# Opening, banks and tail of a fused state-space and expert block: another order of the work, and the last element's expert bias added by VectorE

**Profile.** How to read it: one execution, slowest core, us unless ns; L and a number is a source line. 1 busy time by engine, 2 the same in 40 slices (tenths; PEclk the granted TensorE clock), 3 DMA queues, 4 the chain that set the end, 5 groups by cost and what they waited for, 6 DMA issues and landing times.

```text
span 209.6 us, 2992 instructions
## 1 busy us (share of the span) xinstructions
PE 175.4 (84%) x990; PEld 103.4 (49%) x990; DVE 168.4 (80%) x281; ACT 127.5 (61%) x283; POOL 120.4 (57%) x95
## 2 busy tenths in 40 slices
PE   8679999119936788887999997599999999899993
PEld 6238875004302123441556664165655666678782
DVE  0697289968999999969998996959988896687524
ACT  2547587997981752678477576537558663335442
POOL 0053225647791975996199999997969684200000
PEclk9966999757995755995899999979999999999999
DMA  6900033771341104050010303200000000001100
GB/s 199 331 2 3 25 100 91 203 287 53 100 109 41 50 0 103 0 150 0 3 50 3 102 0 93 60 0 0 0 3 0 2 0 5 0 25 61 64 28 25
DMA packets 17215, 12.43 MB, mean 59 GB/s; under 512 B 1736, under 2 KB 16560, under 8 KB 17072
## 3 DMA queue, kind: packets, MB, share of 16 engines
q1 hardware_dynamic: 15872, 11.14, 17.7%
q10 hardware_dynamic: 1328, 1.10, 1.7%
HBM read 8.03 MB, written 4.19 MB: 58 GB/s over the span
## 4 chain that ended last, share of the span: by engine, by line
PE 52%; DVE 16%; ACT 12%; issue 11%; POOL 7%; POOLq 1%; DVEq 0%; ACTq 0%
PE work L1059 17%; PE work L960 6%; DVE state L801 6%; PE y_ps L1018 5%; PE delta_ps L944 4%; POOL state L547 4%; PE du_ps L976 3%; PE delta_ps L976 3%; DVE du_ps L792 3%; ACT da L592 3%; PE work L1057 3%; ACT gate_z L605 2%; PE du_ps L979 2%; PE delta_ps L979 2%; PE y_ps L1016 2%
## 5 line engine op out<-in xcount | busy, mean ns | idle before, releaser
L547 POOL TENSOR_TENSOR state<-state,c_rep 128x1024 f32<-128x1024 f32 x31 | 72.9, 2355 | 24.2 <-DVE state L801 23.9
L801 DVE TENSOR_TENSOR_SCAN state<-da,du_ps 128x512 f32<-128x512 f32 x64 | 77.3, 1209 | 1.6 <-ACT da L592 1.6
L592 ACT ACTIVATE da<-delta_ps,a_neg 128x256 f32<-128x256 f32 x128 | 53.1, 471 | 22.3 <-PE delta_ps L976 18.4
L1059 PE MATMUL work<-ew,xnt 128*128 128x256 f32 x256 | 64.7, 382 | 0.0
L689 ACT ACTIVATE relus<-work,mask 128x256 f32<-128x256 f32 x64 | 30.3, 473 | 39.3 <-PE work L1059 37.8
L792 DVE TENSOR_TENSOR du_ps<-du_ps,b_rep 128x512 f32<-128x512 f32 x64 | 43.6, 681 | 11.4 <-PE du_ps L976 6.6
L1059 PEld LDWEIGHTS work<-ew,xnt 128*128 128x128 f32 x256 | 44.4, 194 | 8.6
L976 PE MATMUL du_ps<-stack,spread 96*128 96x512 bf16 x60 | 25.0, 416 | 19.0 <-DVE state L801 14.6
L976 PE MATMUL delta_ps<-stack,spread 96*128 96x512 bf16 x60 | 25.4, 424 | 2.8 <-ACT da L592 2.8
L1018 PE MATMUL y_ps<-state,gather 128*32 128x256 f32 x256 | 23.6, 451 | 0.0
L976 PEld LDWEIGHTS du_ps<-stack,spread 96*128 96x128 bf16 x60 | 6.1, 102 | 33.6 <-DVE state L801 16.4
(11 more groups left out here) (98 smaller groups left out, 196.9 us busy)
## 6 DMA issues: line engine op xcount, KB each, us to landing
turn<-parts SPq DMA_DIRECT2D x9, 256.0 KB, 2.6
stack<-turn SPq DMA_DIRECT2D x18, 128.0 KB, 2.9
ew<-ew_in SPq DMA_DIRECT2D x1, 2048.0 KB, 8.1
xs<-x_in ACTq DMA_DIRECT2D x1, 1024.0 KB, 8.7
out<-x SPq DMA_DIRECT2D x8, 128.0 KB, 1.8
turn<-parts SPq DMA_DIRECT2D x6, 128.0 KB, 1.9
stack<-turn SPq DMA_DIRECT2D x12, 64.0 KB, 2.0
ctx<-ctxt SPq DMA_DIRECT2D x2, 256.0 KB, 4.4
```

The costliest lines, as they stand in the source:

```text
L547: nc.gpsimd.tensor_tensor(strips, strips, c_wide, ALU.mult).then_inc(scaled, 1)
L592: ins = nc.scalar.activation(da[:, m % DA_RING, cols], delta_ps[:, m % 2, cols], ACT.Exp, scale=a_neg[:, at:at + 1])
L801: nc.vector.tensor_tensor_scan(state[:, m // NU % RING, cols], da[:, m % DA_RING, :], du_ps[:, m % DU_RING, :], 0.0, ALU.mult, ALU.add).th ...
L1059: ins = nc.tensor.matmul(ps, xnt[:, b, t, k, :], ew[:, k, cols], start=False, stop=(k == 1))
```

**Timings so far.**

| | before |
|---|---|
| time, median of 3 runs (lowest to highest) | 210.21 us (209.83 to 211.05) |
| the profiled execution: time, span | 211.42 us, 209.6 us |
| busy: PE, DVE, ACT, POOL | 175.4, 168.4, 127.5, 120.4 us |
| scan on DVE (L801), 64 times | 77.3 us, 1209 ns each |
| product with B on DVE (L792), 64 times | 43.6 us, 681 ns each |
| scaling by C on POOL (L547), 31 times | 72.9 us, 2355 ns each |
| expert units on PE: L1059 x256, L1057 x64 | 64.7 us, 17.8 us |
| chain that ended last: PE, DVE, ACT, issue, POOL | 52%, 16%, 12%, 11%, 7% |

**Task.**

```python
x1 = in_proj_w @ ctx; xc = causal_conv4(x1); u = silu(xc + conv_b)
dt_lo, B, C = split(x_proj_w @ u)
delta = softplus(dt_proj_w @ dt_lo + dt_proj_b); A = -exp(A_log)
state = state * exp(delta * A) + (delta * u) * B      # 256 channels x 16 states, over 256 steps
y = (sum_n state * C + D * u) * silu(layernorm(x))
x = x + tanh(g_xattn) * y
...
h = layernorm(x)
top2 = top_k(h @ gate_w + gate_b, 2)
out = relu(h @ expert_w[e] + expert_b[e])             # e in 0..7
x = x + tanh(g_ffn) * mean(out[top2])
```

**Modification.** The opening on ScalarE and VectorE is reordered: VectorE copies `dt_lo` of the first element between the taps of the second convolution, the activations of elements 2 and 3 move to the task `z_gates`, which moves from bank 3 to bank 4, and the statistics of x are split over the first scans. TensorE's filler products are 30, 30, 42 and 16 instead of 30, 50 and 30, and write another bank. In each bank the preparation of the next element stands last, some of its steps are one or two banks earlier or later, and the third element has eight expert units beside the scans instead of seven. GpSimd takes `low` ahead of the scaling by C. For 14 of the last element's 16 units TensorE leaves the bias out; VectorE adds it from rows that eight DMAs have copied to all partitions, ScalarE masks in place, and each unit is added to the result by itself (`onto`). The four `finish` tasks stand between these.

```diff
-PREPARE = (("dt_lo", -26), ("b_rep", -25), ("c_rep", -24), ("dt0", -22), ("dt1", -22), ("soft", -20), ("delta", -18),
-           ("high", -17), ("rest", -17), ("mid", -12), ("low", -9))
-PREPARE_1 = (("dt_lo", 0), ("b_rep", 0), ("c_rep", 1), ("dt0", 2), ("dt1", 2), ("soft", 2), ("delta", 4), ("high", 5),
-             ("rest", 5), ("mid", 7), ("low", 8))
+PREPARE = (
+    (("dt_lo", -16), ("b_rep", -16), ("c_rep", -15), ("dt0", -14), ("dt1", -14), ("soft", -14), ("delta", -12), ("high", -11), ("rest", -11), ("mid", -9), ("low", -8)),
+    (("dt_lo", -26), ("b_rep", -25), ("c_rep", -24), ("dt0", -22), ("dt1", -22), ("soft", -21), ("delta", -18), ("high", -17), ("rest", -17), ("mid", -12), ("low", -8)),
+    (("dt_lo", -26), ("b_rep", -25), ("c_rep", -24), ("dt0", -23), ("dt1", -22), ("soft", -20), ("delta", -18), ("high", -17), ("rest", -17), ("mid", -12), ("low", -10)),
+)
 BUSY_AHEAD = 30
-BUSY_BETWEEN = 50
-BUSY_THEN = 30
-
-Z_BANK = 3
-
-FINISH = (("gate", 4), ("yt", 5), ("residual", 6), ("normalize", 8), ("xt", 9), ("logits", 10), ("choose", 11))
-FINISH_2 = (("gate", 3), ("yt", 4), ("residual", 5), ("normalize", 7), ("xt", 8), ("logits", 9), ("choose", 10))
-UNITS_FROM = 14
-UNITS_IN = 13
-UNITS_FROM_2 = 11
-UNITS_IN_2 = 13
+BUSY_INPUT = 30
+BUSY_BETWEEN = 42
+BUSY_THEN = 16
+
+Z_BANK = 4
+
+FINISH = ((("gate", 4), ("yt", 5), ("residual", 6), ("normalize", 8), ("xt", 9), ("logits", 10), ("choose", 11)),
+          (("gate", 4), ("yt", 5), ("residual", 6), ("normalize", 7), ("xt", 8), ("logits", 9), ("choose", 10)),
+          (("gate", 3), ("yt", 4), ("residual", 5), ("normalize", 7), ("xt", 8), ("logits", 9), ("choose", 10)))
+UNITS_FROM = (14, 14, 10, 14)
+UNITS_IN = (15, 13, 12, 13)
+UNITS_LATE = (0, 0, 0, 0)
 FINISH_LAG = 4
 
-AHEAD = (("yt", 1), ("residual", 0), ("xt", 3), ("logits", 0), ("choose", 0))
+FINISH_BEHIND = (1, 2, 10, 11)
+AHEAD_OF_C = ('low',)
+
+AHEAD = (("yt", 1), ("residual", 0), ("xt", 3), ("logits", 1), ("choose", 0))
...
+def biased_by_vector(b, unit):
+
+    return b == NB - 1 and 0 < unit < UNITS - 1
...
-        for name, bank in PREPARE_1 if b == 1 else PREPARE:
-            at[(0 if b == 1 else banks * b) + bank].append((name, b))
...
+    for b in range(1, NB):
+        for name, bank in PREPARE[b - 1]:
+            at[banks * b + bank].append((name, b))
...
-    tail += left + finishes
+    tail += left
     for unit in range(UNITS):
-        tail += [("expert", b, unit)] + extra(b, unit)
+        tail.append(("expert", b, unit))
+        if unit in FINISH_BEHIND:
+            tail.append(finishes.pop(0))
+        if unit:
+            tail.append(("onto", b, unit - 1))
+    tail.append(("onto", b, UNITS - 1))
...
+            def repeat_bias():
+
+                sp.wait_ge(in_ready, H * NB // PAIR)
+                sp.wait_ge(u_done, NB)
+                sp.wait_ge(yz_done, 2)
+                for e in range(NE):
+                    row = eb_in.rearrange("(e q) j -> e (q j)", e=NE)[e:e + 1, :]
+                    sp.dma_start(bias_rows(e), row.broadcast_to([P, DI])).then_inc(ld_bias, 16)
...
-            pool.wait_ge(z_vars, 1)
-            nc.gpsimd.tensor_tensor(rstd[:], var_eps[:], v("power"), ALU.pow).then_inc(z_rstd, 1)
-            pool.wait_ge(z_rstd, 1)
-            nc.gpsimd.tensor_tensor(neg_mean_rstd[:], neg_mean[:], rstd[:], ALU.mult).then_inc(z_bias, 1)
...
+            pool.wait_ge(z_vars, 1)
+            nc.gpsimd.tensor_tensor(rstd[:], var_eps[:], v("power"), ALU.pow).then_inc(z_rstd, 1)
+            pool.wait_ge(z_rstd, 1)
+            nc.gpsimd.tensor_tensor(neg_mean_rstd[:], neg_mean[:], rstd[:], ALU.mult).then_inc(z_bias, 1)
...
+                    if task[0] in AHEAD_OF_C:
+                        run[task[0]](*task[1:])
...
                 nc.scalar.preload_act_table_set("silu_and_others")
+                activate_u(2)
+                activate_u(3)
                 act.wait_ge(z_bias, 1)
...
+                if biased_by_vector(b, unit):
+                    await_read(act, "expert", b, unit)
+                    relu = relus[:, tile % 2, e * DI:(e + 1) * DI]
+                    nc.scalar.activation(relu, relu, ACT.Relu, scale=mask[:, b, unit // NE, e:e + 1]).then_inc(masked, 1)
+                    return
...
-            run["dt_lo"](0)
-            activate_u(2)
-            activate_u(3)
...
+            def copy_dt_lo():
+
+                ps = await_slot(dve, "dt_lo", 0)
+                nc.vector.tensor_copy(dt_lo[:, 0, :], ps[0:DR, :]).then_inc(free_of("dt_lo", 0), 1)
...
+                    if lag == DC - 1 and between is not None:
+                        between()
...
+            def add_bias(b, unit):
+
+                if not biased_by_vector(b, unit):
+                    return
+                if unit == 1:
+                    dve.wait_ge(ld_bias, 16 * NE)
+                t, e = divmod(unit, NE)
+                ps = await_slot(dve, "expert", b, unit)
+                nc.vector.tensor_tensor(relu_of(b, t, e, e + 1), ps, bias_rows(e), ALU.add).then_inc(
+                    free_of("expert", b, unit), 1)
...
+            def onto(b, unit):
+
+                t, e = divmod(unit, NE)
+                await_relu(b, unit)
+                ins = nc.vector.scalar_tensor_tensor(out=x1[:, b, t, :], in0=relu_of(b, t, e, e + 1),
+                                                     scalar=half_tanh[:, 0:1], in1=x1[:, b, t, :],
+                                                     op0=ALU.mult, op1=ALU.add)
+                if e == NE - 1:
+                    ins.then_inc(res_done, 1)
+                else:
+                    link(ins)
...
+            def z_stats(first, end):
+
+                for t in range(first, end):
+                    last = nc.vector.bn_stats(stats[:, t, :], xs[:, t // H, t % H, :])
+                return last
+
+            def z_moments():
+
+                link(z_stats(5, NB * H))
+                for t in range(NB * H):
+                    last = nc.vector.bn_aggr(moments[:, t, :], stats[:, t, :])
+                link(last)
+                nc.vector.tensor_scalar(neg_mean[:], moments[:, :, 0], -1.0, None, ALU.mult)
+                nc.vector.tensor_scalar(var_eps[:], moments[:, :, 1], EPS, None, ALU.add).then_inc(z_vars, 1)
+
             convolve(0)
-            convolve(1)
+            convolve(1, copy_dt_lo)
 
             dve.wait_ge(ld_x, 16)
-            for t in range(NB * H):
-                last = nc.vector.bn_stats(stats[:, t, :], xs[:, t // H, t % H, :])
-            link(last)
-            for t in range(NB * H):
-                last = nc.vector.bn_aggr(moments[:, t, :], stats[:, t, :])
-            link(last)
-            nc.vector.tensor_scalar(neg_mean[:], moments[:, :, 0], -1.0, None, ALU.mult)
-            nc.vector.tensor_scalar(var_eps[:], moments[:, :, 1], EPS, None, ALU.add).then_inc(z_vars, 1)
             delta_of(0, 0)
+            z_stats(0, 3)
             dve.wait_ge(a_exped, 1)
             nc.vector.tensor_scalar(a_neg[:], a_exp[:], A_LEAST, -1.0, ALU.max, ALU.mult).then_inc(a_made, 1)
 
             dve.wait_ge(tanh_done, 1)
             link(nc.vector.tensor_scalar(half_tanh[:], tanh_g[:, 1:2], 0.5, None, ALU.mult))
             make_dbu(0)
...
+            z_stats(3, 5)
...
                         delta_of(0, 1)
+                        z_moments()
...
-                    nc.tensor.matmul(delta_ps[:, 0, 0:P], ones[:], ones[:], start=True, stop=True)
+                    nc.tensor.matmul(du_ps[:, DU_RING - 1, 0:P], ones[:], ones[:], start=True, stop=True)
...
-                nc.tensor.matmul(ps, ones[:], eb_rows[:, cols], start=True, stop=False)
+                rows = biased_by_vector(b, unit)
+                if not rows:
+                    nc.tensor.matmul(ps, ones[:], eb_rows[:, cols], start=True, stop=False)
                 for k in range(2):
-                    ins = nc.tensor.matmul(ps, xnt[:, b, t, k, :], ew[:, k, cols], start=False, stop=(k == 1))
+                    ins = nc.tensor.matmul(ps, xnt[:, b, t, k, :], ew[:, k, cols], start=(k == 0 and rows),
+                                           stop=(k == 1))
...
+            keep_busy(BUSY_INPUT)
             for name, b in FIRST:
                 run[name](b)
-                if name == "dt0":
-
-                    pe.wait_ge(conv_done, H * NB // PAIR)
+                if name == "dt1":
```

More of the change, by code:

```diff
@@ L74 @@
 FIRST = (("dt_lo", 0), ("b_rep", 0), ("dt0", 0), ("dt1", 0), ("c_rep", 0))
-PREPARE = (("dt_lo", -26), ("b_rep", -25), ("c_rep", -24), ("dt0", -22), ("dt1", -22), ("soft", -20), ("delta", -18),
-           ("high", -17), ("rest", -17), ("mid", -12), ("low", -9))
-PREPARE_1 = (("dt_lo", 0), ("b_rep", 0), ("c_rep", 1), ("dt0", 2), ("dt1", 2), ("soft", 2), ("delta", 4), ("high", 5),
-             ("rest", 5), ("mid", 7), ("low", 8))
-BUSY_AHEAD = 30
-BUSY_BETWEEN = 50
-BUSY_THEN = 30
-Z_BANK = 3
-FINISH = (("gate", 4), ("yt", 5), ("residual", 6), ("normalize", 8), ("xt", 9), ("logits", 10), ("choose", 11))
```

(73 more changed lines are left out.)

**After the run.** New time over old: 0.9626, so faster.

The changed kernel takes 203.73 us (median of 6 runs, 201.79 to 205.77) against 211.54 us of the kernel before (6 runs, 209.83 to 212.33). The ratio is 0.9626, with a 95% interval of 0.9569 to 0.9683: faster by 3.7%. The medians take every run, the ratios only the runs within 1.5% of the fastest of their kernel, which leaves out two of the changed kernel's six (205.33 and 205.77 us; the other four have a median of 203.1 us). The two profiled executions have spans of 209.6 and 201.9 us, 7.7 us apart, and both took within 0.2 us of their kernel's median.

What follows compares the result with a forecast made beforehand. The prediction took VectorE's scans, 64 pairs of product and scan in order, to pace the kernel. From 210.2 us it took 1.0 (opening), 1.5 (gates) and 1.0 (tail), giving 206.7 us, range 203.2 to 209.8 us.

Steps and rivals of the forecast that it cites:

- The opening's first read: Opening: ScalarE's read of the first projected step, at 17.73 us, can start about 2.5 us earlier.
- The fillers: Opening: fewer filler matmuls follow ScalarE's first read; no size of its own given.
- the term: Opening: start about 2.5 us earlier, 1.5 us given back to the statistics of x, net 1.0 us won.
- The statistics between the scans: Opening: statistics of x (2.70 us for eight) stand partly between the first scans and give back 1.5 us.
- The gates one bank later: Gates: eight activations one bank later let one bank more be made ahead, worth up to 1.9 us; 1.5 us taken.
- Opening and gates together: First scans: the opening's net gain of 1.0 us and the gates' gain of 1.5 us.
- The order inside the later banks, and the low part ahead of the scaling on GpSimd, I count as nothing: Middle: task order inside the later banks and low ahead of GpSimd's scaling, counted as no gain.
- The bias by VectorE wins nothing: Tail: TensorE's unit falls from 0.97 to 0.86 us, but VectorE's work takes as much; no gain, perhaps 0.4 us cost.
- One unit of the third element fewer in the tail and one ahead of the logits: Tail: one third-element unit fewer there and one unit placed ahead of the logits win 1.4 us.

**Why the prediction came out right, and which step of it missed.**

Scans are counted from 0 to 63; the order and the banks of the middle are the order of tasks within one slice of the schedule (a bank, with one scan) and the choice of the slices in which they stand. "Low" is the last task that prepares the next element, 2.13 us on GpSimd; "the scaling" is GpSimd's product with C.

The kernel became 7.8 us faster (211.54 to 203.73 us by the medians, 7.7 us between the profiled spans), where 3.5 us were forecast. The measured time lies inside the range, 0.5 us above its lower end: the way was right, but less than half of the gain was foreseen, and that the range holds the rest is luck, as 3.4 us of it come from a part that was counted as nothing. The main cause of the outcome is two reorderings that take waits out of the stream of scans: with the opening put back alone the kernel took 206.1 us (against 203.7 us; its profiled span 4.4 us longer, in the longest of its four runs), and with the order and banks of the middle put back alone 207.2 us (3.2 us longer in the span). With the bias put back on TensorE alone it took 204.1 us (0.3 us longer). By the spans the three sum to 7.9 us, by the medians to 6.1 us, of 7.7 and 7.8 us measured; the runs of one kernel spread over 1 to 4 us, so the split is no closer than that.

- **The opening's first read** was forecast 2.5 us earlier, since ScalarE no longer does two activations ahead of it. It moved from 17.73 to 15.28 us. Right.
- **The fillers** were named and not sized. The first spread product had stood 2.5 us behind the finished values, behind 30 fillers; now it stands 0.9 us behind them. That is the 1.6 us that were missing from the term. They can't be had alone: the kernel before with just the new fillers took 216.2 us, against 212.2 us of the kernel before run with it, as TensorE then idled for 3.5 us and ran 42 fillers in 4.13 us at a granted clock of 0.58 instead of 2.52 us at 1.00. That start costs 0.9 us; the rest arose later, mostly where the granted clock was lower than before.
- **The statistics between the scans** were to give back 1.5 us; the distance from scan 0 to scan 1 grew by 2.0 us (3.55 to 5.54 us), and 0.4 us of it came back by scan 5. Right, within 0.1 us.
- **The gates one bank later** were to give 1.5 us. The distance from scan 5 to scan 6 fell from 3.41 to 1.71 us, by 1.7 us, of which 0.6 us was gone again by scan 8. Right in kind. Opening and gates together moved the scans by 3.6 us against 2.5 us forecast.
- **"The order inside the later banks, and the low part ahead of the scaling on GpSimd, I count as nothing"** is the step that failed. With order, banks and low as they were, the kernel took 3.4 us longer (207.2 against 203.7 us). Three things came out of it. First, low: put behind the scaling alone it left the time at 204.1 us, so for the change as it is the guess held within the spread. Second, the order isn't nothing: with the order alone put back the kernel took 212.7 us, 9.0 us more. With low behind the scaling as well it took 207.0 us. The difference, 5.7 us by these medians and 4.8 us between the profiled spans, is low running ahead of four small GpSimd operations that ScalarE's normalization waits for; the 3.3 us that are left stand ahead of scans 27 and 28, where a task that prepares the next element takes one of the two shared PSUM slots first, TensorE waits 1.60 us, and then works at a granted clock of 0.50 instead of 1.00. Third, the banks: with only the old banks the kernel took 207.4 us. With them TensorE is busy for just 1.0 of 3.4 us ahead of scan 46, the granted clock behind that falls to 0.50, and 4.03 us pass ahead of scan 48; with the first element's expert units spread over two banks more, the clock stays at 1.00 and it is 2.46 us. With the old banks the order makes no difference that the runs show (207.4 and 207.2 us). The forecast judged the moves by the work in them, which did not change. It should have read, bank by bank, which tasks ask for the two shared PSUM slots, what a queue holds ahead of a small operation that another engine waits for, and where TensorE is left with little to do ahead of work that the scans wait for.
- **The bias by VectorE wins nothing**: right, within the spread. A unit without the bias is 0.86 us of TensorE, as forecast, but VectorE's became 0.87 us, and 1.25 us around a finish, and from the last element's first unit to the end it took 19.2 us against 19.3 us.
- **One unit of the third element fewer in the tail and one ahead of the logits** were to give 1.4 us; the stretch from the last scan to the last element's first unit shrank by 1.3 us. But the unit moved beside the scans cost 0.9 us there (the distance from scan 59 to 60 grew from 1.71 to 2.57 us), which the forecast had as free, so about 0.4 us is left.

What stays open: what each task move of the new banks is worth by itself, since all old banks were put back together (the clock ahead of scan 48 goes with the banks in every trace, but no run moves the first element's units alone); and the worth of the opening more closely than 2.4 us (medians) to 4.4 us (profiled spans).

**What to carry to other kernels.**

A task that is moved without changing its work was not free here: list for each slice of the schedule the shared buffers it takes and the small operations behind it in each queue, and look who waits for them. Read the granted clock of each slice too: spreading the same products over more slices took a wait from 4.03 to 2.46 us here. Here such moves worked in sets, so test parts by putting one back at a time in the new kernel, and in pairs where one surprises; a part that is worth nothing by itself cost about 5 us here with the wrong neighbour. Moving work from the limiting engine to an idle one wins only down to the other's own time for the unit, and here the two were nearly equal (0.86 and 0.87 us).

**What the runs showed of the hardware.**

- Filler products did not hold TensorE's clock behind a wait. In the kernel before with only the new fillers, 42 products of 128 columns behind an idle time of 3.51 us took 4.13 us at a granted clock of 0.58; in the changed kernel, without that wait, the same 42 took 2.52 us at 1.00. In the kernel before, 50 of them took 4.29 us at 0.67, behind a stretch of 2.3 us at 0.50.
- In the kernel before, TensorE was busy for 1.02 of 3.42 us over two scans, with two idle times of about 1.2 us, and the granted clock of the next 1.71 us was 0.50. In the changed kernel it was busy for 3.27 of 3.42 us at the same place, and the clock stayed at 1.00.
- A switch of ScalarE's activation table took 1.28 us, and the next activation started with it: in the kernel with the old opening the activation before the load ends at 16.92 us, the load runs from 16.94 to 18.22 us, and the next activation starts at 18.23 us. The Trainium skill ("ScalarE: Activation LUTs", section "What ACT_TABLE_LOAD costs") gives 1283 ns for the load, which agrees, and a further 1380 ns of draining for each switch, which this trace doesn't show; the measurement decides.
- In each opening one VectorE operation of 128x512 of the second element's softplus took 2.72 us: before, the first one (38.04 us), which takes 1.35 us in later elements, and after, the second one (36.33 us), which takes 0.69 us. No run here isolates the cause.
